# Layer 0 of a two-layer AdaLN network: the remainder of the second normalisation computed by VectorE instead of GpSimd

## Chip, cores and metric

One core of a Trainium2 chip runs the whole program. The metric is the device time of one execution in microseconds; for the kernel before it is the median of three runs. The profile is of one more execution.

## The reference, cut to what matters

Eight sequences of 256 steps and 512 features go through two layers. Layer 0 is a selective state-space scan followed by a gated feed-forward block with ternary weights; layer 1 is attention followed by a gated feed-forward block. Only layer 0 is touched.

```python
h = _layernorm(x) * (1 + ca) + sa
# scan over the steps: h_t = dA_t * h_{t-1} + dt*B*x ;  y = sum over 16 states of h*C, plus D*x
x = x + ga * _L0_attn_ref(h, ...)
h = _layernorm(x) * (1 + cb) + sb          # the second normalisation
# feed-forward: 1376 inner features
gate = einsum('bsh,ih->bsi', h, Wg) * ag
up   = einsum('bsh,ih->bsi', h, Wu) * au
x = x + gb * einsum('bsi,hi->bsh', silu(gate) * up, Wd) * ad
```

## The kernel before

Features lie on the 128 partitions, in 4 tiles of 128, and the 256 steps lie along the free axis. Each engine has its own program, written by one function `part(step, b, i)` per engine, and `body(bo, bs, bf, bp, part)` calls these in one order for all engines. One body works on four sequences at once: it scans sequence `bs`, runs the feed-forward of `bf` (one behind), ends the feed-forward of `bo` (two behind), and prepares `bp` (one ahead). `whole` runs one body without a feed-forward, one for sequence 0's feed-forward, five in a loop, one for sequence 6's, and a body for sequence 7's feed-forward in which nothing is scanned, and last a short one. There are thus eight places where a feed-forward begins, seven of them in a body that scans. "Body" below is one such call.

A body has eight chunks, `c` = 0 to 7, each of 8 states of one feature tile, as a tile of 128 x 2048. For each chunk:

- ScalarE computes the decays `dA` with eight activations (`decays`, L522).
- VectorE runs the scan over `dA` and `w` in place (L677), makes the input of the next chunk, the product by B (`times_b`, L649, here called the next product), and multiplies the scan's result by C (L683).
- TensorE adds up the states with an identity matrix (`sum_states`, L735).

Between these stand the feed-forward's steps. VectorE adds the residual (`x1`, L690), ScalarE takes the statistics, GpSimd takes the power -1/2 (L492), ScalarE normalises, TensorE turns the result over to features (`lift`, L723). In step `h2` ScalarE writes the normalised input twice, as full fp32 (`h2`, which is the memory of `xr`) and rounded (`h2h`), L614, eight activations. The remainder `h2l` = `h2` - `h2h` then makes the product with the ternary weights precise: `gate_up` (L751) multiplies both `h2h` and `h2l` by each weight tile, and its first call waits for `h2_ready`, the signal of the remainder. VectorE ends the gate (L696, L700, the tile `hh`), TensorE projects down (`project_down`, L761), and step `out` (L705, L709) of `bo` writes the result of the feed-forward.

The remainder is made by GpSimd, in the step `h2` of chunk 1:

```python
elif step == "h2":
    wait(pool, h2f_ready, b, 1)
    pool.tensor_tensor(h2l[:], h2, h2h[:].bitcast(F32), ALU.subtract).then_inc(h2_ready.sem, 1)
```

Three tiles of `w` and two of `dA` rotate, and three of `hh`: L700 waits with the signal `down` until TensorE has read the `hh` of three tiles before. Apart from such signals nothing orders the engines; each executes its own list in order. SyncE issues the loads; that of `xr` for the next sequence waits for `h2_ready` too.

Of the kernel before, what the change touches and what calls it, by code (L numbers as in the profile page):

```python
# [6 lines left out]
F32 = mybir.dt.float32  # L7
# [3 lines left out]
ALU = mybir.AluOpType  # L11
# [26 lines left out]
CH = HALF * KT  # L38
# [21 lines left out]
def wait(eng, signal, b, k):  # L60

    eng.wait_ge(signal.sem, signal.at(b, k))
# [209 lines left out]
def layer0(nc, io, scr, w0, flag):  # L272


    with ExitStack() as ctx:
# [44 lines left out]
        h2 = xr[:].rearrange("p a (c t) -> p (a c) t", c=2)  # L320
# [63 lines left out]
        def body(bo, bs, bf, bp, part):  # L384


            for c in range(CH):
                if bs is not None:
                    part("scan", bs, c)
                if c == 0:  # L390
                    if bo is not None:
                        part("keep", bo, 0)
                    if bf is not None:
                        part("gate", bf, 0)
                if c < 2 and bo is not None:
                    part("inner", bo, late + c)
                if c == 1 and bf is not None:
                    part("norm2", bf, 0)
                if c == 2 and bo is not None:
                    part("out", bo, 0)  # L400
                if bf is not None:
                    for m in tiles_of[c][0]:
                        part("inner", bf, m)
                if bs is not None:
                    part("after", bs, c)
                if c == 1 and bo is not None:
                    part("last", bo, 0)
                if bf is not None:
                    if c == 0:
                        part("x1", bf, 0)  # L410
                    if c == 1:
                        part("lift", bf, 0)
                        part("h2", bf, 0)
                    for m in tiles_of[c][1]:
                        part("inner", bf, m)
                if bp is not None:
                    for name, at in inputs:
                        if at == c:
                            part(name, bp, 0)
# [61 lines left out]
        @block.gpsimd  # L481
        def _(pool):
            pool.memset(mhalf[:], -0.5).then_inc(set_up.sem, 1)
            pool.memset(eps[:], EPS).then_inc(set_up.sem, 1)
            pool.memset(minus_one[:], -1.0).then_inc(set_up.sem, 1)

            pool.memset(dA[:, :, :, 0:1], 0.0).then_inc(set_up.sem, 1)
            pool.wait_ge(set_up.sem, 4)

            def rsqrt(b, j, ve, rs):  # L490
                wait(pool, ve_ready[j], b, 1)
                pool.tensor_tensor(rs[:], ve[:], mhalf[:], ALU.pow).then_inc(rs_ready[j].sem, 1)  # L492

            def part(step, b, i):
                if step == "stats1":
                    rsqrt(b, 0, ve1, rs1)
                elif step == "x1":
                    rsqrt(b, 1, ve2, rs2)
                elif step == "h2":
                    wait(pool, h2f_ready, b, 1)  # L500
                    pool.tensor_tensor(h2l[:], h2, h2h[:].bitcast(F32), ALU.subtract).then_inc(h2_ready.sem, 1)  # L501

            whole(pool, part)

# [122 lines left out]
        @block.vector  # L627
        def _(dve):
            for s in (hh_ready, scanned, w_ready, x2_ready):
                dve.sem_inc(s.sem, s.ahead)  # L630
            dve.wait_ge(const_in.sem, 80)
            dve.wait_ge(set_up.sem, 5)

            a0, a1 = vecs[:, 2 * KT:2 * KT + MI], vecs[:, 2 * KT + MI:2 * KT + 2 * MI]
            dve.tensor_scalar(a0, a0, 0.5, None, ALU.mult).then_inc(set_up.sem, 1)
            dve.wait_ge(set_up.sem, 6)
            dve.tensor_tensor(a1, a1, a0, ALU.mult).then_inc(set_up.sem, 1)
            dve.wait_ge(set_up.sem, 7)

            def times_b(b, c):  # L640
                h, k, s = c // KT, c % KT, c % WR
                if k == 0:
                    wait(dve, bc_in[h], b, 32)

                if c >= WR:
                    wait(dve, summed, b, c + 1 - WR)
                else:
                    before(dve, summed, b, slot_before(c) + 1)
                dve.tensor_tensor(w[:, s], dtx[:, k].unsqueeze(1).broadcast_to([P, NH, T]), Bb[:, h],  # L649
                                  ALU.mult).then_inc(b_ready.sem, 1)  # L650

            def part(step, b, i):
                if step == "log":
                    wait(dve, u_ready, b, 1)
                    dve.scalar_tensor_tensor(e[:], u[:], -1.0, e[:], ALU.add, ALU.subtract).then_inc(c_ready.sem, 1)
                    wait(dve, c_ready, b, 1)
                    dve.tensor_tensor(zr[:], zr[:], e[:], ALU.subtract).then_inc(zc_ready.sem, 1)
                elif step == "dt":

                    wait(dve, l_ready, b, 1)  # L660
                    wait(dve, zc_ready, b, 1)
                    before(dve, dA_ready, b, CH)
                    dve.scalar_tensor_tensor(dt[:], ln, ln_one[:, 0:1], zr[:], ALU.subtract, ALU.add  # L663
                                             ).then_inc(dt_ready.sem, 1)
                    wait(dve, dt_ready, b, 1)
                    wait(dve, h_ready, b, 1)
                    before(dve, b_ready, b, CH)
                    dve.tensor_tensor(dtx[:], dt[:], hT[:], ALU.mult).then_inc(dtx_ready.sem, 1)
                elif step == "first":
                    wait(dve, dtx_ready, b, 1)  # L670
                    times_b(b, 0)
                elif step == "scan":
                    s = i % WR
                    wait(dve, dA_ready, b, i + 1)
                    wait(dve, b_ready, b, i + 1)
                    ws = w[:, s].rearrange("p n t -> p (n t)")
                    dve.tensor_tensor_scan(ws, dA[:, i % DR].rearrange("p n t -> p (n t)"), ws, 0.0,  # L677
                                           ALU.mult, ALU.add).then_inc(scanned.sem, 1)
                    if i + 1 < CH:
                        times_b(b, i + 1)  # L680
                elif step == "after":
                    wait(dve, scanned, b, i + 1)
                    dve.tensor_tensor(w[:, i % WR], w[:, i % WR], Cb[:, i // KT], ALU.mult  # L683
                                      ).then_inc(w_ready.sem, 1)
                elif step == "x1":
                    wait(dve, xr_in, b, 16)
                    dve.wait_ge(kept.sem, kept.at(b, 0))
                    wait(dve, yT_ps, b, 1)
                    for t in range(TT):
                        ins = dve.scalar_tensor_tensor(x1[:, t], xr[:, t], 1.0, tp[:, t], ALU.mult, ALU.add,  # L690
                                                       accum_out=sum2[:, t:t + 1])
                    ins.then_inc(x1_ready.sem, 1)
                elif step == "inner":
                    r, s = rows_of(i), i % GR
                    wait(dve, sg_ready, b, i + 1)
                    dve.scalar_tensor_tensor(sg[0:r, s], sg[0:r, s], 1.0, gu[0:r, s, 0, :],  # L696
                                             ALU.add, ALU.mult).then_inc(q_ready.sem, 1)
                    wait(dve, q_ready, b, i + 1)
                    wait(dve, down, b, max(i + 1 - HR, 0))
                    dve.scalar_tensor_tensor(hh[0:r, i % HR], gu[0:r, s, 1, :], au(i, r), sg[0:r, s],  # L700
                                             ALU.mult, ALU.mult).then_inc(hh_ready.sem, 1)
                elif step == "out":
                    wait(dve, rowG_in, b, 16)
                    wait(dve, down, b, MI)
                    dve.tensor_tensor(op[:], op[:], rowG[:].unsqueeze(1).broadcast_to([P, TT, D]),  # L705
                                      ALU.mult).then_inc(og_ready.sem, 1)
                    wait(dve, og_ready, b, 1)
                    wait(dve, kept, b, 1)
                    dve.tensor_tensor(xo[:], xo[:], op[:], ALU.add).then_inc(x2_ready.sem, 1)  # L709

            whole(dve, part)

        @block.tensor
# [888 lines left out]
```

## Time and profile before

| | |
|---|---|
| median of 3 runs | 1696.11 us |
| lowest and highest | 1693.97, 1702.22 us |
| profiled execution: its time, its span | 1698.29, 1696.5 us |
| TensorE, VectorE, ScalarE, GpSimd busy in the span | 80%, 67%, 42%, 16% |
| mean granted TensorE clock in the span | 0.901 |

The span is the time from the first to the last instruction. Times in the rows count from its start. In the rows PE is TensorE, PEld its weight load, DVE VectorE, ACT ScalarE, POOL GpSimd, SP SyncE; a name such as l_w is the tile `w` of a layer. The seven scanning bodies with a feed-forward begin about every 92 us between 204 and 829 us.

### The profile page before, as it was taken

The numbers are of one execution on the slowest core, as the hardware profiler recorded it, in microseconds if no ns is written. First come the engines' busy times: TensorE is split into PE (matmuls) and PEld (weight loads), VectorE is DVE, ScalarE is ACT, GpSimd is POOL, SyncE is SP. The second block draws the span as 40 slices with busy tenths as digits, with TensorE's granted clock in tenths as the row PEclk, the third lists the DMA queues.
The fourth block names the chain that finished last, engine by engine and source line by source line (L and its number), as shares of the span: only waits on it lengthen the run. The fifth ranks groups of instructions, "written<-read, shape, count | busy, mean of one in ns | idle before, by whom it ended". The sixth has DMA issues, their size and how long they took to land. (4 is left out here: it accounts for less than half of the span.)

```text
span 1696.5 us, 23847 instructions
## 1 busy us (share of the span) xinstructions
PE 1361.6 (80%) x9154; PEld 1019.5 (60%) x9154; DVE 1135.8 (67%) x1036; ACT 720.5 (42%) x1483; POOL 270.3 (16%) x303
## 2 busy tenths in 40 slices
PE   5626689898989798988793177899999999999896
PEld 1215466666767576766562155767767676777565
DVE  4549999999999999999524435545464646454522
ACT  2276475646565656554312213242424242424141
POOL 0000000001010101000002121323232323232112
PEclk9758899998999999999995678999999999999897
DMA  9431111210211211210004726251434343424210
GB/s 377 149 125 51 63 70 63 82 62 32 86 57 50 93 50 62 81 50 32 19 1 153 163 51 138 55 131 53 112 70 107 72 112 66 111 52 114 44 41 19
DMA packets 62025, 140.78 MB, mean 83 GB/s; under 512 B 14416, under 2 KB 32336, under 8 KB 53776
## 3 DMA queue, kind: packets, MB, share of 16 engines
q1 hardware_dynamic: 61968, 140.00, 28.7%
q8 instruction: 38, 0.62, 0.2%
q14 instruction: 19, 0.16, 0.0%
HBM read 113.76 MB, written 25.69 MB: 82 GB/s over the span
## 5 line engine op out<-in xcount | busy, mean ns | idle before, releaser
L677 DVE TENSOR_TENSOR_SCAN l_w<-l_dA,l_w 128x2048 f32<-128x2048 f32 x64 | 282.8, 4418 | 10.2 <-ACT l_dA L522 9.4
L735 PE MATMUL ys<-l_w,l_ident 128*128 128x256 f32 x1024 | 243.1, 392 | 33.5 <-DVE l_w L683 33.5
L735 PEld LDWEIGHTS ys<-l_w,l_ident 128*128 128x128 f32 x1024 | 199.7, 197 | 79.2 <-DVE l_w L683 38.8
L751 PE MATMUL gu<-l_h2h,w 128*128 128x256 f32 (+1 forms) x704 | 202.3, 321 | 48.3 <-POOL l_h2l L501 31.9
L522 ACT ACTIVATE l_dA<-l_dt,l_A 128x255 f32<-128x255 f32 x512 | 210.5, 500 | 36.4 <-DVE l_dt L663 34.5
L751 PE MATMUL gu<-l_h2l,w 128*128 128x256 f32 (+1 forms) x704 | 185.2, 297 | 0.0
L751 PEld LDWEIGHTS gu<-l_h2h,w 128*128 128x128 f32 (+1 forms) x704 | 143.4, 204 | 63.5 <-issue 28.6
L761 PE MATMUL op<-w,l_hh 128*128 128x512 f32 (+1 forms) x352 | 166.6, 601 | 8.5 <-DVE l_hh L700 8.5
L1312 DVE TENSOR_REDUCE l_nm<-l_bank 128x6 f32<-128x768 f32 x128 | 118.2, 953 | 77.0 <-PE l_bank L1407 76.0
L649 DVE TENSOR_TENSOR l_w<-l_dtx,l_Bb 128x2048 f32<-128x2048 f32 x64 | 159.9, 2499 | 0.0
L751 PEld LDWEIGHTS gu<-l_h2l,w 128*128 128x128 f32 (+1 forms) x704 | 143.5, 204 | 5.8 <-issue 5.3
L683 DVE TENSOR_TENSOR l_w<-l_w,l_Cb 128x2048 f32<-128x2048 f32 x64 | 146.0, 2282 | 0.0
L492 POOL TENSOR_TENSOR l_rs<-l_ve,l_mhalf 128x2 f32<-128x2 f32 x16 | 29.9, 1868 | 651.1 <-ACT l_ve L534 651.1
L1231 ACT ACTIVATE l_work<-l_bank 128x768 f32<-128x768 f32 x128 | 96.9, 809 | 74.6 <-PE l_bank L1429 74.6
L1326 DVE RECIPROCAL l_fh<-l_tp 128x256 f32<-128x256 f32 x32 | 56.2, 1758 | 80.0 <-PE l_tp L1448 80.0
L1386 PE MATMUL l_bank<-l_maskb,l_identb 128*128 128x256 bf16 x256 | 52.2, 287 | 69.3 <-DMA l_Ks<-s_qk 40.8
L761 PEld LDWEIGHTS op<-w,l_hh 128*128 128x128 f32 (+1 forms) x352 | 62.7, 193 | 63.0 <-issue 49.2
L1366 PE MATMUL l_bank<-l_h2h,l_wh 128*128 128x256 f32 x256 | 82.0, 320 | 9.9 <-DVE l_nm L1312 6.5
L1366 PE MATMUL l_pv<-l_hh,l_wh 128*128 128x256 f32 x256 | 75.8, 296 | 6.1 <-POOL l_hl L1129 4.3
L1367 PE MATMUL l_bank<-l_h2l,l_wh 128*128 128x256 f32 x256 | 79.5, 311 | 0.0
L1368 PE MATMUL l_bank<-l_h2h,l_wl 128*128 128x256 f32 x256 | 79.3, 310 | 0.0
L622 ACT ACTIVATE l_sg<-gu,l_vecs 128x256 f32<-128x256 f32 (+1 forms) x88 | 41.7, 473 | 83.6 <-PE gu L751 82.1
(194 smaller groups left out, 2655.9 us busy)
## 6 DMA issues: line engine op xcount, KB each, us to landing
l_Bb<-s_bc SPq DMA_DIRECT2D x16, 1024.0 KB, 4.5
l_Cb<-s_bc SPq DMA_DIRECT2D x16, 1024.0 KB, 6.7
wm<-in_wmod SPq DMA_DIRECT2D x6, 2048.0 KB, 13.5
l_Qs<-s_qk SPq DMA_DIRECT2D x96, 128.0 KB, 4.9
l_Ks<-s_qk SPq DMA_DIRECT2D x96, 128.0 KB, 6.8
raw<-in_w SPq DMA_DIRECT2D x8, 1024.0 KB, 12.8
s_qk<-l_rph SPq DMA_DIRECT2D x32, 256.0 KB, 2.2
s_qk<-l_rpl SPq DMA_DIRECT2D x32, 256.0 KB, 2.5
```

The lines of the kernel that those rows point to most:

```text
L522: ins = act.activation(dA[:, s, n, 1:T], dt[:, k, 1:T], ACT.Exp, scale=A[:, k, h * NH + n:h * NH + n + 1])
L649: dve.tensor_tensor(w[:, s], dtx[:, k].unsqueeze(1).broadcast_to([P, NH, T]), Bb[:, h], ALU.mult).then_inc(b_ready.sem, 1)
L677: dve.tensor_tensor_scan(ws, dA[:, i % DR].rearrange("p n t -> p (n t)"), ws, 0.0, ALU.mult, ALU.add).then_inc(scanned.sem, 1)
L683: dve.tensor_tensor(w[:, i % WR], w[:, i % WR], Cb[:, i // KT], ALU.mult).then_inc(w_ready.sem, 1)
L735: ins = pe.matmul(ys[:, k], ident[:], w[:, s, n], start=False, stop=(h == HALF - 1 and k % 2 == 1 and n == NH - 1), skip_group_check=True)
L751: ins = pe.matmul(gu[0:r, s, g, :], wk, hk, start=(k == 0 and part_ is h2h), stop=last)
L761: ins = pe.matmul(op[:, t, :], hh[0:r, s, t * P:(t + 1) * P], w0f[0:r, a:a + D], start=(m == 0), stop=(m == MI - 1))
L1231: act.activation(PT[:, g % PR], bank[:, 2 * (g % 2):2 * (g % 2) + 2, 0:3 * P], ACT.Exp).then_inc(exp_ready.sem, 1)
L1312: dve.tensor_reduce(nm[:, :, :, i].rearrange("p c r -> p r c"), bank[:, 2 * (i % 2):2 * (i % 2) + 2, 0:3 * P] .rearrange("p r (c n) -> p r ...
L1366: pe.matmul(out_, a_h, b_h, start=first, stop=False)
L1367: pe.matmul(out_, a_h, b_l, start=False, stop=False)
L1368: return pe.matmul(out_, a_l, b_h, start=False, stop=last)
```

## The change

`h2l` is computed by the same subtraction on VectorE, in a new step "low" at chunk 2. To place it, the next product is split from the step "scan" into a step "next", and "low" is called between the two. The step "h2" of GpSimd is gone; GpSimd keeps only the powers in layer 0. Nothing else differs: the same signals are waited for and given.

```diff
@@ body
                 if bs is not None:
                     part("scan", bs, c)
+                if c == 2 and bf is not None:
+                    part("low", bf, 0)
+                if bs is not None:
+                    part("next", bs, c)
                 if c == 0:
@@ gpsimd
-                elif step == "h2":
-                    wait(pool, h2f_ready, b, 1)
-                    pool.tensor_tensor(h2l[:], h2, h2h[:].bitcast(F32), ALU.subtract).then_inc(h2_ready.sem, 1)
@@ vector
-                    if i + 1 < CH:
-                        times_b(b, i + 1)
+                elif step == "next" and i + 1 < CH:
+                    times_b(b, i + 1)
+                elif step == "low":
+                    wait(dve, h2f_ready, b, 1)
+                    dve.tensor_tensor(h2l[:], h2, h2h[:].bitcast(F32), ALU.subtract).then_inc(h2_ready.sem, 1)
```

Line numbers of the changed kernel: from ScalarE's program to the scan they are one higher (L522 becomes L523, L649 L650, L677 L678), behind the new step four higher (L683 L687, L700 L704, L751 L755); GpSimd's power is at L496.

VectorE's list in the loop's body, chunk 2, before (the scan is listed as SCALAR_TENSOR_TENSOR; L62 is arithmetic on registers):

```order
L683 TENSOR_TENSOR l_w<-l_w,l_Cb 128x2048
L677 SCALAR_TENSOR_TENSOR l_w<-l_dA,l_w 128x2048
L649 TENSOR_TENSOR l_w<-l_dtx,l_Bb 128x2048
L62 ISA
L62 REGISTER_ALU
L705 TENSOR_TENSOR op<-op,l_rowG 128x1024
L709 TENSOR_TENSOR l_xo<-l_xo,op 128x1024
```

The same place in the changed kernel:

```order
L687 TENSOR_TENSOR l_w<-l_w,l_Cb 128x2048
L678 SCALAR_TENSOR_TENSOR l_w<-l_dA,l_w 128x2048
L684 TENSOR_TENSOR l_h2l<-l_xr,l_h2h 128x1024
L650 TENSOR_TENSOR l_w<-l_dtx,l_Bb 128x2048
L62 ISA
L62 REGISTER_ALU
L709 TENSOR_TENSOR op<-op,l_rowG 128x1024
L713 TENSOR_TENSOR l_xo<-l_xo,op 128x1024
```

One instruction stands newly between the scan of chunk 2 and the next product; the rest keeps its order.

In the body for sequence 7's feed-forward, where nothing is scanned, VectorE's list before:

```order
L700 SCALAR_TENSOR_TENSOR l_hh<-gu,l_vecs,l_sg 96x256
L705 TENSOR_TENSOR op<-op,l_rowG 128x1024
L709 TENSOR_TENSOR l_xo<-l_xo,op 128x1024
L696 SCALAR_TENSOR_TENSOR l_sg<-l_sg,gu 128x256
L700 SCALAR_TENSOR_TENSOR l_hh<-gu,l_vecs,l_sg 128x256
```

And changed:

```order
L704 SCALAR_TENSOR_TENSOR l_hh<-gu,l_vecs,l_sg 96x256
L684 TENSOR_TENSOR l_h2l<-l_xr,l_h2h 128x1024
L709 TENSOR_TENSOR op<-op,l_rowG 128x1024
L713 TENSOR_TENSOR l_xo<-l_xo,op 128x1024
L700 SCALAR_TENSOR_TENSOR l_sg<-l_sg,gu 128x256
```

Here the remainder stands ahead of the two instructions of `out` for sequence 6, which are behind its wait now.

## Rows read from the trace of the kernel before

**Rows 1.** The page: busy shares of the whole span, and VectorE in 40 slices.

```profile
PE 1361.6 (80%) x9154; PEld 1019.5 (60%) x9154; DVE 1135.8 (67%) x1036; ACT 720.5 (42%) x1483; POOL 270.3 (16%) x303
DVE  4549999999999999999524435545464646454522
```

**Rows 2.** Stretches from remainder to remainder; VectorE's busy time and instructions, clock, DMA.

```profile
305.38:396.81 91.43, 89.34 (x57) 0.96 0.18 67
396.81:489.30 92.49, 89.39 (x57) 0.94 0.18 66
```

**Rows 3.** Groups of VectorE's instructions from 200 to 829 us, costliest first.

```profile
L677 DVE TENSOR_TENSOR_SCAN l_w<-l_dA,l_w 128x2048 f32<-128x2048 f32 x55 | 243.0, 4418 | 10.0 <-ACT l_dA L522 9.4
L700 DVE SCALAR_TENSOR_TENSOR l_hh<-gu,l_vecs,l_sg 128x256 f32<-128x256 f32 (+1 forms) x75 | 36.3, 484 | 6.1 <-PE op L761 3.2
```

**Rows 4.** Order of time, VectorE around chunk 2 of one body: start, duration, instruction.

```profile
393.14 4.43 DVE L677 TENSOR_TENSOR_SCAN l_w<-l_dA,l_w 128x2048 f32<-128x2048 f32 x1 [1.40 <-ACT l_dA L522]
397.48 4.37 DVE L649 TENSOR_TENSOR l_w<-l_dtx,l_Bb 128x2048 f32<-128x2048 f32 x1
401.78 1.22 DVE L705 TENSOR_TENSOR op<-op,l_rowG 128x1024 f32<-128x1024 f32 x1
403.03 1.22 DVE L709 TENSOR_TENSOR l_xo<-l_xo,op 128x1024 f32<-128x1024 f32 x1
404.17 2.29 DVE L683 TENSOR_TENSOR l_w<-l_w,l_Cb 128x2048 f32<-128x2048 f32 x1
...
411.65 2.27 DVE L649 TENSOR_TENSOR l_w<-l_dtx,l_Bb 128x2048 f32<-128x2048 f32 x1
413.83 0.41 DVE L696 SCALAR_TENSOR_TENSOR l_sg<-l_sg,gu 128x256 f32<-128x256 f32 x1
```

**Rows 5.** Order of time, GpSimd: a remainder, the one least late, and the last.

```profile
396.81 2.90 POOL L501 TENSOR_TENSOR l_h2l<-l_xr,l_h2h 128x1024 fp32r<-128x1024 f32 x1 [7.56 <-ACT l_h2h L614]
...
765.14 2.52 POOL L501 TENSOR_TENSOR l_h2l<-l_xr,l_h2h 128x1024 fp32r<-128x1024 f32 x1 [9.33 <-ACT l_h2h L614]
...
843.52 2.34 POOL L501 TENSOR_TENSOR l_h2l<-l_xr,l_h2h 128x1024 fp32r<-128x1024 f32 x1 [9.18 <-ACT l_h2h L614]
```

**Rows 6.** All next products of the kernel, by their line: minimum, median, maximum in ns.

```profile
L649 DVE TENSOR_TENSOR l_w<-l_dtx,l_Bb x64: 2264/2267/4377, 114.8 to 810.7; 128x2048 f32<-128x2048 f32 x64
```

**Rows 7.** The same from the page's costliest groups: busy in us, mean ns.

```profile
L649 DVE TENSOR_TENSOR l_w<-l_dtx,l_Bb 128x2048 f32<-128x2048 f32 x64 | 159.9, 2499 | 0.0
```

**Rows 8.** A subtraction of this shape and rounding on VectorE, in layer 1.

```profile
L1289 DVE TENSOR_TENSOR l_wl<-l_xr,l_wh x3: 1218/1221/1226, 915.2 to 953.8; 128x1024 fp32r<-128x1024 f32 x3
```

**Rows 9.** Order of time, ScalarE in the same body: decays, then the two writings' first and last.

```profile
389.83 3.28 ACT L522 ACTIVATE l_dA<-l_dt,l_A 128x255 f32<-128x255 f32 x8
393.01 0.55 ACT L614 ACTIVATE l_xr<-tp,l_colB 128x256 f32<-128x256 f32 x1
...
396.16 0.57 ACT L614 ACTIVATE l_h2h<-tp,l_colB 128x256 fp32r<-128x256 f32 x1
```

**Rows 10.** Order of time, VectorE: the scan of chunk 2 in the last scanning body.

```profile
761.10 4.42 DVE L677 TENSOR_TENSOR_SCAN l_w<-l_dA,l_w 128x2048 f32<-128x2048 f32 x1 [0.55 <-ACT l_dA L522]
```

**Rows 11.** Order of time, TensorE where the feed-forward begins, in this and the last body.

```profile
399.84 0.57 PE L751 MATMUL gu<-l_h2h,w 128*128 128x256 f32 x1 [3.92 <-POOL l_h2l L501]
...
845.91 0.58 PE L751 MATMUL gu<-l_h2h,w 128*128 128x256 f32 x1 [6.27 <-POOL l_h2l L501]
```

**Rows 12.** Order of time, VectorE: a wait for TensorE later in the body.

```profile
428.56 0.48 DVE L700 SCALAR_TENSOR_TENSOR l_hh<-gu,l_vecs,l_sg 128x256 f32<-128x256 f32 x1 [0.79 <-PE op L761]
```

**Rows 13.** Stretches of 3 us: busy PE, PEld, DVE, ACT, POOL, then clock; two bodies.

```profile
416.00:419.00 3.00, 3.00 (x11) 2.05 (x10) 2.96 (x4) 0.00 (x0) 0.00 (x0) 0.52 0.00 0
...
509.00:512.00 3.00, 3.00 (x13) 1.41 (x12) 2.96 (x4) 0.00 (x0) 0.00 (x0) 1.00 0.00 0
```

**Rows 14.** Order of time, VectorE in the body without a scan.

```profile
838.87 1.23 DVE L705 TENSOR_TENSOR op<-op,l_rowG 128x1024 f32<-128x1024 f32 x1 [3.99 <-PE op L761]
...
850.24 0.42 DVE L696 SCALAR_TENSOR_TENSOR l_sg<-l_sg,gu 128x256 f32<-128x256 f32 x1 [8.87 <-ACT l_sg L622]
```

## The prediction, made before the changed kernel was run

> **What bounds the kernel now.** The page comes first. VectorE is busy 67% of the span, but its 40 slices show nine tenths and more from about 100 us to 800 us, which is layer 0 [rows 1]. TensorE leads over the whole span at 80%, yet that is mostly layer 1, which this change doesn't touch. So the question is what one microsecond of VectorE's list is worth in layer 0.
>
> The stretches from one remainder to the next answer it. One body takes 91.43 or 92.49 us, and VectorE is busy for 89.34 and 89.39 of them [rows 2]. The four such stretches from 305.38 to 673.10 alternate between the two lengths. What is left is told by the groups of VectorE's instructions: the scans lost 9.4 us waiting for ScalarE's decays, and the end of the gate 3.2 us waiting for TensorE's down projection [rows 3]. The first is 1.40 us in a body, before the scan of chunk 2 [rows 4]. It hangs on VectorE itself: ScalarE begins its statistics when VectorE has added the residual, and works on without a gap until these decays. If VectorE comes earlier, the wait comes earlier with it and keeps its length. VectorE therefore bounds layer 0, and from the scan of chunk 2 on, each microsecond taken out of its list shortens the body by about as much.
>
> Then the place itself. After that scan stands the next product, and it took 4.37 us here [rows 4]. Of 64 such products the median is 2.267 us, the longest 4.377 [rows 6]. How many are long can be worked out from the group's busy time: 64 x 2.267 = 145.1, the group shows 159.9 [rows 7], and 14.8 / 2.11 is 7.0. Seven is the number of scanning bodies with a feed-forward. The timeline shows what is beside them: GpSimd's remainder begins at 396.81 and lasts 2.90, to 399.71 [rows 5]. The product ends at 397.48 + 4.37 = 401.85, which is 2.14 after GpSimd's end, and that is nearly the whole of a product by itself. It didn't run slowly, it stood still until GpSimd had finished. So the remainder costs VectorE already, while it is not in its list.
>
> The Trainium skill has this as a rule: in "SBUF — State Buffer", section "Who interferes with whom", a VectorE instruction with two inputs in SBUF and a GpSimd instruction that reads SBUF exclude each other, and the one that begins first holds the port until it ends. Both here are such instructions. A share of bandwidth in place of a lock would leave some of GpSimd's work to overlap; the row shows none, and the sum below goes by the row.
>
> **The change part by part.**
>
> *Taken away: GpSimd's remainder, 8 times.* In seven bodies the product gets its usual length. I count from start to start, since VectorE's instructions overlap at their ends: 401.78 - 397.48 = 4.30 before, and 413.83 - 411.65 = 2.18 for an undisturbed product [rows 4]. That frees 2.12 us.
>
> *Added: the subtraction on VectorE.* Before is no such instruction in layer 0, but layer 1 has its like: a subtraction of 128 x 1024 with a rounded result, 1.221 us [rows 8]. From start to start the second instruction of `out`, of equal shape and length, takes 404.17 - 403.03 = 1.14 [rows 4]. Bounds are these two, 1.14 and 1.22; I take 1.14, since the product behind it doesn't wait for its result, as the product by C doesn't for that of `out`. Net for a body: 2.12 - 1.14 = 0.98 us; for seven 6.9 (6.3 by the other bound).
>
> *The new wait.* VectorE now waits for `h2h`. Behind it in its list are the next product, `out`, and the product by C, for which TensorE's sums wait. GpSimd began at 396.81 on the same signal [rows 5], and the scan ends at 393.14 + 4.43 = 397.57 [rows 4]: `h2h` is there 0.76 us before VectorE can use it. This margin isn't luck. The scan is released by the decays, and the eight writings stand right behind these on ScalarE, from 393.01 to 396.16 + 0.57 = 396.73 [rows 9]: 3.72 us against 4.43 of the scan, both from the same moment. The least margin is in the last scanning body, 761.10 + 4.42 = 765.52 against 765.14 [rows 5, 10], still 0.38. I put the wait at nothing. If that cover failed, each microsecond of lateness would cost 7 us.
>
> *TensorE's start.* With the subtraction at 397.48 and its end 1.22 later, `h2l` is there at 398.70 and not at 399.71. TensorE stood idle 3.92 us for it [rows 11], so its stop shrinks by 1.0; the gate's first tile and the load of the next residual input, which have the same signal, come earlier by as much, in step with VectorE. No gain of its own, and none of VectorE's gain is held back.
>
> *The body without a scan.* From 843.52 to 845.91 TensorE waits for GpSimd, alone now and 2.34 us long [rows 5, 11]. Here the start of the feed-forward is on the path, since TensorE bounds the tail. The subtraction takes 1.22 in its place: gain 1.12. `out` of sequence 6, at 838.87 before [rows 14], falls behind the wait, and so some 5.7 us later, to about 844.7; it ends by 847.2. The projection that needs its result space comes only behind four gate tiles, and VectorE's own next work is at 850.24, or 849.1 once the tail is 1.1 earlier, so 1.9 us remain and I cost it at nothing. If that cover were gone, it would be 2.4 us once.
>
> *GpSimd's powers* remain where they are; ScalarE doesn't wait for them in the scanning bodies.
>
> The sum is 6.9 + 1.1 = 8.0 us. Against the profiled execution, 1698.3 us with a span of 1696.5, that gives 1690.3; that execution was 2.2 above the median of the runs. From 1696.1 it gives **1688.1 us**, 0.47% less. A difference of about 0.5% (8.5 us) is what a measurement of this kernel can tell from no change, so the forecast is just inside it.
>
> **What a rule says against it.** By the rows, a saturated engine takes on 1.14 us of work and loses 2.12 of standing still. Without the second number the seven bodies would cost 8.0 us more, the tail would give 1.1, and the sum would be +6.9. The Trainium skill, "Perfetto Trace Analysis", section "Optimizing Scalar/DVE Operations", advises to move work off a saturated VectorE, to GpSimd even, but warns that between these two it might not help because they share a port. By the advice this change goes the wrong way; by its warning and the 4.37 us row it doesn't.
>
> **The rivals.**
>
> *The clock of TensorE decides the size.* In one body the clock granted at 416 to 419 was 0.52, in the next body at the same place 1.00 [rows 13]. The second is the upper of its two levels, 2.4 GHz, the first nearly the lower, 1.2 GHz. Where it was low, the down projection came late and VectorE waited 0.79 us [rows 12] and 0.30 once more; that is the whole difference between 91.4 and 92.5, and three bodies had it, 3.2 us in sum [rows 3]. TensorE now stops for 2.9 us in place of 3.9 before. If all such dips vanish, the gain is 8.0 + 3.2 = 11.2, time 1685; if the other four bodies get one each, it is 8.0 - 4.3 = 3.7, time 1692. For either speaks only that they come and go already; against either, that nothing in VectorE's or TensorE's order there is changed.
>
> *Not faster, by the subtraction.* The product's stretch isn't GpSimd's but belongs to the place, say to ScalarE's eight writings. Then only costs come: 7 x 1.14 - 1.1 = +6.9, time 1703. Against it: the product ends 2.14 after GpSimd in the row above, and no other product is long. It decides if the product still takes over 3.4 us. ScalarE's writings end at 396.73, before the product starts, so I give it little.
>
> *Slower, by the wait.* `h2h` comes late and VectorE stands. To turn the gain of 8 into a loss of over 8.5, it would have to be 2.4 us late in each body, which is 3.1 later than now. The eight writings would need 6.8 us in place of 3.7. Nothing seen makes them so; time 1705 and more.
>
> *The gain is swallowed.* The body might be held by something that doesn't move with VectorE, the broadcast loads of B and C or the preparation of the next sequence; then time is 1696 to 1693. No row of VectorE's waits names a load in these bodies.
>
> **How the numbers follow.** The forecast with its own spread of 3 us either way (bound of 6.3, one or two dips more or fewer, noise of the median): 0.72. All dips gone or nearly: 0.10. More dips or partly swallowed, gain under 5: 0.13. Stretch stays: 0.03. Late wait: 0.02. The range from 1683.5 to 1693.5 takes in both clock cases but the last, and leaves out about 2 in 10 with noise. Of the forecast's case the gain is over 8.5 in some 4 of 10, so with the dips gone it makes 0.41 faster, 0.56 within 0.5%, and 0.03 slower.
>
> **What would show it.** Right: product behind the subtraction at 2.27 us in all seven bodies; subtraction 1.22 us with no idle time ahead of it but in the last body; first gate product on TensorE after a stop of 2.9 us and not 3.9; bodies of 90.4 and 91.5 us; TensorE's start in the last body 1.1 sooner after the writings. Wrong: an idle time at the subtraction released by ScalarE, a product still over 4 us, or bodies as long as before with the 1 us found again in front of L704 or the scans.

## The result, and the profile after

The changed kernel takes 1686.0 us (median of 6 runs, 1683.7 to 1687.7), the one before 1695.3 in its six. The ratio is 0.9939 with a 95% interval of 0.9924 to 0.9953: 0.6% faster, between 8 and 13 us. The forecast of 1688.1 was 2 us too high. The gain of 0.6% is a little more than the 0.5% at which the prediction draws its line, but the interval reaches down to 0.47% and so holds the forecast too. Measured once more beside other kernels, it gave 1686.1 us and a ratio of 0.9934 (0.9907 to 0.9960).

VectorE around chunk 2 in one body of the changed kernel, in order of time: start, duration, instruction. It answers to [rows 4].

```profile
391.10 4.42 DVE L678 TENSOR_TENSOR_SCAN l_w<-l_dA,l_w 128x2048 f32<-128x2048 f32 x1 [1.40 <-ACT l_dA L523]
395.45 1.20 DVE L684 TENSOR_TENSOR l_h2l<-l_xr,l_h2h 128x1024 fp32r<-128x1024 f32 x1
396.56 2.28 DVE L650 TENSOR_TENSOR l_w<-l_dtx,l_Bb 128x2048 f32<-128x2048 f32 x1
398.76 1.23 DVE L709 TENSOR_TENSOR op<-op,l_rowG 128x1024 f32<-128x1024 f32 x1
```

From the remainder's start to that of the product it is 1.11 us, from there to `out` 2.20. Together 3.31, against 4.30 for the long product alone: 0.99 less. The remainder has no idle time in brackets, so `h2h` was there. The gap of 1.40 before the scan has kept its length, as it hangs on VectorE's own addition of the residual.

All next products of the changed kernel, by their line (minimum, median, maximum in ns), to lay beside [rows 6]; then the remainder by its line, with what its engine waited for:

```profile
L650 DVE TENSOR_TENSOR l_w<-l_dtx,l_Bb x64: 2261/2267/2293, 113.7 to 800.7; 128x2048 f32<-128x2048 f32 x64
```

```profile
L684 DVE TENSOR_TENSOR l_h2l<-l_xr,l_h2h x8: 1199/1200/1226, 216.0 to 833.4; 128x1024 fp32r<-128x1024 f32 x8
its engine sat idle before it (us, times) until:
  ACT l_h2h L615: 8.6, 1
```

Not one of the 64 products is long any more, and of eight remainders only the one in the tail waits for ScalarE. Bodies from remainder to remainder (length, VectorE's busy time, clock, DMAs), where [rows 2] had 91.43 and 92.49:

```profile
304.00:395.45 91.45, 88.36 (x59) 0.96 0.18 67
...
485.90:576.35 90.45, 88.36 (x58) 0.98 0.18 67
```

VectorE is busy 0.98 us less in each, and the two lengths of before are there again, each 1.0 shorter. TensorE where the feed-forward begins, in the same body and in the last one, to lay beside [rows 11]:

```profile
396.78 0.38 PE L755 MATMUL gu<-l_h2h,w 128*128 128x256 f32 x1 [2.90 <-DVE l_h2l L684]
...
834.72 0.58 PE L755 MATMUL gu<-l_h2h,w 128*128 128x256 f32 x1 [5.10 <-DVE l_h2l L684]
```

The stops are 2.90 and 5.10 us, 1.02 and 1.17 shorter than before.

**Where the time went.** The profiled spans are 1696.5 and 1683.5 us: 13.0 less, more than the medians say. Landmarks of three profiles divide this up: the start of chunk 2's scan in the first and in the last of the seven bodies, TensorE's start of the last feed-forward, and VectorE's first memset of layer 1.

| landmark, us | before | changed | changed, run again |
|---|---|---|---|
| first scan of chunk 2 with a feed-forward | 212.80 | 211.70 | 212.50 |
| last scan of chunk 2 | 761.10 | 752.05 | 754.82 |
| last feed-forward begins | 845.91 | 834.72 | 837.48 |
| layer 1 begins | 899.64 | 887.49 | 891.03 |
| end of span | 1696.5 | 1683.5 | 1685.7 |

From the first landmark to the third, which holds all eight remainders, the gain is 10.1 in the first profile (633.11 - 623.02) and 8.1 in the second (633.11 - 624.98). The sum of the forecast for that stretch was 8.0. The 2.0 between the two profiles of one and the same kernel lie in VectorE's wait for the down projection, which the prediction puts down to TensorE's clock: in the first profile one body has this wait, in the second three, as before. The group of VectorE's instructions that ends the gate shows both (the last number is that wait), beside [rows 3]:

```profile
L704 DVE SCALAR_TENSOR_TENSOR l_hh<-gu,l_vecs,l_sg 128x256 f32<-128x256 f32 (+1 forms) x75 | 36.3, 484 | 4.1 <-PE op L765 1.1
```

```profile
L704 DVE SCALAR_TENSOR_TENSOR l_hh<-gu,l_vecs,l_sg 128x256 f32<-128x256 f32 (+1 forms) x75 | 36.3, 484 | 6.1 <-PE op L765 3.2
```

The rest lies where nothing was changed: up to 1.1 us before the first landmark, up to 1.0 from the third to the fourth, and layer 1, which took 796.9 us before, 796.0 and 794.7 in these two. Over all eleven profiles of this study layer 1 lies between 791.2 and 801.9, with the same code.

### The profile page after: what moved, and what is told of

Same layout as the page of the kernel before. It is cut to its first block and busy times, and to the rows that moved or that the text cites. A ratio compares the mean times of both kernels' runs of the same rounds, so it can differ in the third digit from the quotient of the medians.

```text
span 1683.5 us, 23847 instructions
## 1 busy us (share of the span) xinstructions
PE 1359.2 (81%) x9154; PEld 1015.3 (60%) x9154; DVE 1130.0 (67%) x1044; ACT 719.7 (43%) x1483; POOL 248.0 (15%) x295
## 5 line engine op out<-in xcount | busy, mean ns | idle before, releaser
L678 DVE TENSOR_TENSOR_SCAN l_w<-l_dA,l_w 128x2048 f32<-128x2048 f32 x64 | 282.8, 4419 | 10.3 <-ACT l_dA L523 9.4
L739 PE MATMUL ys<-l_w,l_ident 128*128 128x256 f32 x1024 | 248.3, 398 | 32.3 <-DVE l_w L687 32.3
L739 PEld LDWEIGHTS ys<-l_w,l_ident 128*128 128x128 f32 x1024 | 203.5, 201 | 79.5 <-DVE l_w L687 37.6
L755 PE MATMUL gu<-l_h2h,w 128*128 128x256 f32 (+1 forms) x704 | 194.4, 312 | 44.2 <-DVE l_h2l L684 23.7
L523 ACT ACTIVATE l_dA<-l_dt,l_A 128x255 f32<-128x255 f32 x512 | 210.6, 500 | 36.1 <-DVE l_dt L664 34.2
L755 PE MATMUL gu<-l_h2l,w 128*128 128x256 f32 (+1 forms) x704 | 178.1, 290 | 0.0
L755 PEld LDWEIGHTS gu<-l_h2h,w 128*128 128x128 f32 (+1 forms) x704 | 137.0, 195 | 59.4 <-DVE l_hh L704 25.2
L687 DVE TENSOR_TENSOR l_w<-l_w,l_Cb 128x2048 f32<-128x2048 f32 x64 | 146.0, 2282 | 0.0
L650 DVE TENSOR_TENSOR l_w<-l_dtx,l_Bb 128x2048 f32<-128x2048 f32 x64 | 145.3, 2270 | 0.0
L755 PEld LDWEIGHTS gu<-l_h2l,w 128*128 128x128 f32 (+1 forms) x704 | 137.3, 195 | 5.8 <-issue 5.3
L496 POOL TENSOR_TENSOR l_rs<-l_ve,l_mhalf 128x2 f32<-128x2 f32 x16 | 29.8, 1866 | 714.5 <-ACT l_ve L535 714.5
L1371 PE MATMUL l_pv<-l_hl,l_wh 128*128 128x256 f32 x256 | 73.3, 286 | 0.0
```

Of the source, the lines that this page charges most:

```text
L523: ins = act.activation(dA[:, s, n, 1:T], dt[:, k, 1:T], ACT.Exp, scale=A[:, k, h * NH + n:h * NH + n + 1])
L739: ins = pe.matmul(ys[:, k], ident[:], w[:, s, n], start=False, stop=(h == HALF - 1 and k % 2 == 1 and n == NH - 1), skip_group_check=True)
L755: ins = pe.matmul(gu[0:r, s, g, :], wk, hk, start=(k == 0 and part_ is h2h), stop=last)
L1371: pe.matmul(out_, a_h, b_l, start=False, stop=False)
```

## The experiments

Each is an edit of the changed kernel. Times are medians, and ratios are to the kernel before on the same chip.

**1. No remainder at all.** What does the subtraction still cost on VectorE, and is VectorE the bound?

In place of the remainder `h2l` is filled once, at the start, with values that never change. TensorE still multiplies it, so its work is the same, and the feed-forward computes with a wrong remainder.

```diff
...
-        h2f_ready, h2_ready = S("h2f_ready", 1), S("h2_ready", 1)
+        h2f_ready, zeroed = S("h2f_ready", 1), S("zeroed", 0)
+        h2_ready = h2f_ready
...
-                elif step == "low":
-                    wait(dve, h2f_ready, b, 1)
-                    dve.tensor_tensor(h2l[:], h2, h2h[:].bitcast(F32), ALU.subtract).then_inc(h2_ready.sem, 1)
...
```

> The changed kernel without the remainder: h2l is set once at the start to a constant, TensorE and the load of the residual input wait for h2h itself, so VectorE's list is one instruction of 128 x 1024 shorter in each of 8 bodies (the feed-forward then computes with a wrong remainder). My theory, VectorE bounds the scanning bodies: 7 x 1.14 us less there, and in the tail 1.2 us less on the path, so 9.2 us below the changed kernel, about 1677 us. Rival, the gain of the change came from TensorE's earlier start and VectorE has slack: the seven bodies gain nothing from the shorter list, only the tail 1.2 us, about 1685 us.

Measured: 1675.5 us, ratio 0.9877 (0.9856 to 0.9899), 10.5 below the changed kernel. The products are all short and one follows the scan at once:

```profile
387.87 4.42 DVE L680 TENSOR_TENSOR_SCAN l_w<-l_dA,l_w 128x2048 f32<-128x2048 f32 x1 [1.40 <-ACT l_dA L524]
392.21 2.27 DVE L652 TENSOR_TENSOR l_w<-l_dtx,l_Bb 128x2048 f32<-128x2048 f32 x1
```

The scans of chunk 2 are 89.30 us apart (387.87 to 477.17), against 90.45 in the changed kernel: 1.15 for an instruction of 1.11 from start to start. That is what the bodies must show if VectorE bounds them. It doesn't exclude the rival by itself, that the gain comes from TensorE's earlier start: TensorE waits here for `h2h` alone and starts still earlier, after a stop of 1.06 us in place of 2.90. Experiment 4 separates the two.

**2. A subtraction on GpSimd that nobody needs.** Only the simultaneous reading is put back.

```diff
...
+                elif step == "h2":
+                    before(pool, spared, b, 1)
+                    wait(pool, h2f_ready, b, 1)
+                    pool.tensor_tensor(spare[:], w0f[:, 0:KT * T], w0f[:, KT * T:2 * KT * T], ALU.subtract).then_inc(spared.sem, 1)
...
```

> The changed kernel, and on GpSimd, where the remainder stood before, a subtraction of the same size of two constant stretches of SBUF into a spare tile that nobody reads; nothing waits for it. My theory, the lock between two readers of SBUF: in each of seven bodies the subtraction of VectorE or the product behind it stands still for about 2.1 us, and in the tail up to 2.3 us once, so 15 to 17 us above the changed kernel, 1701 to 1703 us. Rival, the long product came from ScalarE's writings or the place: no change, 1686 us.

Measured: 1700.4 us, ratio 1.0022 (1.0008 to 1.0036), 14.4 above the changed kernel. The whole gain is gone and a little more. VectorE in one body, then GpSimd in the same:

```profile
396.10 4.42 DVE L684 TENSOR_TENSOR_SCAN l_w<-l_dA,l_w 128x2048 f32<-128x2048 f32 x1 [1.40 <-ACT l_dA L529]
400.44 3.31 DVE L690 TENSOR_TENSOR l_h2l<-l_xr,l_h2h 128x1024 fp32r<-128x1024 f32 x1
403.68 2.28 DVE L656 TENSOR_TENSOR l_w<-l_dtx,l_Bb 128x2048 f32<-128x2048 f32 x1
```

```profile
399.83 2.84 POOL L508 TENSOR_TENSOR l_spare<-w 128x1024 f32<-128x1024 f32 x1 [7.61 <-ACT l_h2h L621]
```

Now it is the remainder that is 2.11 us too long, and the product behind it is short. GpSimd ends at 402.67; the remainder ends at 403.75, 1.08 later, nearly its own length. The two instructions start on the same signal, that of `h2h`, but share no tile, and neither waits for the other. What stands still is whatever VectorE has next. The stretch goes with GpSimd and not with the place or with ScalarE. All seven remainders in scanning bodies take 3.31 us: 7 x 2.11 = 14.8, close to the 14.4 measured.

The expectation had up to 2.3 us more for the last body, and they didn't come. There VectorE begins its remainder at 849.97, 0.11 us ahead of GpSimd, and it takes its usual 1.23; GpSimd's subtraction takes 3.35 in place of some 2.3. In the scanning bodies GpSimd was the first, since it could begin while VectorE was still in its scan. Which of the two stands still is decided by the order in which they begin.

**3. Work of GpSimd that only writes.** The same place, with a memset of the spare tile behind a product of 128 x 2 that takes the wait.

```diff
...
+                    pool.tensor_tensor(tiny[:], mhalf[:], mhalf[:], ALU.mult)
+                    pool.memset(spare[:], 0.0).then_inc(spared.sem, 1)
...
```

> The same with a memset of the spare 128 x 1024 tile on GpSimd in place of the subtraction, behind a product of 128 x 2 that takes the wait: work of GpSimd at the same time that only writes SBUF. If only reading conflicts, VectorE's instructions keep 1.20 and 2.27 us and the time is that of the changed kernel, 1686 us. Rival, any GpSimd instruction that touches SBUF stops VectorE: seven times the memset's length, 7 to 15 us more, 1693 to 1701 us.

Measured: 1686.0 us, ratio 0.9936 (0.9919 to 0.9953), that of the changed kernel. VectorE's remainder, and GpSimd at the same time:

```profile
395.52 1.20 DVE L691 TENSOR_TENSOR l_h2l<-l_xr,l_h2h 128x1024 fp32r<-128x1024 f32 x1
```

```profile
395.53 0.95 POOL L509 MEMSET l_spare<- 128x1024 f32 x1
```

The memset runs from 395.53 to 396.48, all of it inside the remainder, and costs nothing. So writing alone doesn't exclude. The plain difference is that the subtraction reads SBUF and the memset doesn't, though it does no arithmetic either, and this run doesn't separate the two. The Trainium skill puts it down to the reading, in "SBUF — State Buffer", section "Who interferes with whom": two SBUF inputs on VectorE conflict with a GpSimd instruction that reads SBUF, not with one that only writes it. Experiments 2 and 3 agree with both halves.

**4. The remainder behind the next product.** The same work for VectorE, TensorE 2.2 us later.

```diff
-                if c == 2 and bf is not None:
-                    part("low", bf, 0)
                 if bs is not None:
                     part("next", bs, c)
+                if c == 2 and bf is not None:
+                    part("low", bf, 0)
```

> The remainder on VectorE, but behind the next product and not ahead of it: VectorE's list has the same work, TensorE's feed-forward begins 2.2 us later than in the changed kernel, 1.2 later than in the one before. My theory: the seven bodies are as in the changed kernel, the tail too, time 1686 us with up to 2 us either way from the clock of TensorE. Rival, TensorE's start is on the path: 7 x 2.2 = 15 us more, 1701 us; a part of it if its start matters through the gate.

Measured: 1688.7 us, ratio 0.9950 (0.9930 to 0.9970). The interval holds the changed kernel's ratio, and the profile says where 2 to 3 us could lie. TensorE where the feed-forward begins, then VectorE's scans of chunk 2 on both sides of it:

```profile
401.79 0.57 PE L755 MATMUL gu<-l_h2h,w 128*128 128x256 f32 x1 [5.10 <-DVE l_h2l L684]
```

```profile
393.92 4.42 DVE L678 TENSOR_TENSOR_SCAN l_w<-l_dA,l_w 128x2048 f32<-128x2048 f32 x1 [1.40 <-ACT l_dA L523]
...
484.37 4.42 DVE L678 TENSOR_TENSOR_SCAN l_w<-l_dA,l_w 128x2048 f32<-128x2048 f32 x1 [1.40 <-ACT l_dA L523]
```

TensorE stopped for 5.10 us, against 2.90 in the changed kernel and 3.92 in the one before. Still the steady bodies, those without a wait for the down projection, are 90.45 us (393.92 to 484.37), as in the changed kernel and 1.0 shorter than before the change. So the gain in these bodies is VectorE's, and not that of TensorE's earlier start. The first body, which has no `out` to fill the time, got a wait of 2.17 us at the gate, and two bodies had the wait for the down projection. So TensorE's start as early as in the changed kernel is worth about 2 us in one body, and nothing in the others.

**5. The remainder ahead of the scan.** The wait without its cover.

```diff
+                if c == 2 and bf is not None:
+                    part("low", bf, 0)
                 if bs is not None:
                     part("scan", bs, c)
-                if c == 2 and bf is not None:
-                    part("low", bf, 0)
```

> The remainder on VectorE ahead of the scan of chunk 2: the same work, but the wait for h2h loses its cover. My theory, the wait is free only because the scan of 4.42 us and ScalarE's eight writings of 3.7 us start at the same moment: VectorE stands 3.6 us more before the remainder in each of seven bodies, so about 25 us above the changed kernel, 1711 us; a little less where ScalarE's next decays no longer wait. Rival, VectorE catches up later in the body because other waits absorb it: under 10 us more, below 1696 us.

Measured: 1715.0 us, ratio 1.0114 (1.0077 to 1.0150), 29 us above the changed kernel. The steady bodies are 94.06 us (401.23 to 495.29), 3.61 more than 90.45, as expected; 7 x 3.6 = 25 of the 29 us. The rest isn't in these bodies; layer 1, at 801.9 us, was the longest of all profiles here.

```profile
401.23 1.23 DVE L684 TENSOR_TENSOR l_h2l<-l_xr,l_h2h 128x1024 fp32r<-128x1024 f32 x1 [5.01 <-ACT l_h2h L615]
402.37 4.42 DVE L678 TENSOR_TENSOR_SCAN l_w<-l_dA,l_w 128x2048 f32<-128x2048 f32 x1
```

The gap of 1.40 for the decays has become 5.01 for `h2h`. The place of the subtraction decides between a ratio of 0.994 and one of 1.011.

**6 to 8. Closing the gap of 1.40 us.** Since VectorE bounds the bodies, the wait for the decays of chunk 2 is the next thing to take. Three edits were tried, with two new orders of ScalarE's work. In the sixth the first statistics of the next sequence go behind the writings:

```diff
-        inputs = (("stats1", 0), ("norm1", 1), ...
+        inputs = (("stats1", 1), ("norm1", 1), ...
```

> The changed kernel with the first statistics of the next sequence taken in chunk 1, behind ScalarE's writings, and not in chunk 0: 3.3 us of ScalarE's work no longer stand ahead of the decays of chunk 2, for which VectorE waits 1.40 us in six bodies and 0.55 in one. If VectorE bounds the bodies this gap closes: 9 us below the changed kernel, 1677 us, unless the decays of chunk 3 then come late because ScalarE waits for GpSimd's power there. Rival, the gap only moves to chunk 3 or to the remainder: 1684 to 1690 us.

Measured: 1697.8 us, ratio 0.9995 (0.9978 to 1.0013). That is 21 us above the 1677 expected, and above the rival's 1684 to 1690 too, by waits that I had not counted. ScalarE in one body:

```profile
390.25 0.48 ACT L540 ACTIVATE l_mr<-l_rs,l_off 128x1 f32<-128x1 f32 x2 [2.37 <-POOL l_rs L496]
```

The statistics had covered the time in which ScalarE would wait for GpSimd's power -1/2. This instruction of 128 x 2 takes GpSimd 2.62 us there, and 0.69 when VectorE is idle (at 823.62 in the changed kernel), probably because the scan holds it up (see the last section). VectorE's gap shrank from 1.40 to 0.54 only, and the late statistics pushed the gate's first activation: a new wait of 1.59 us in five bodies and one of 3.99 in the first. Less what the gap gave back this is some 7 us. Four bodies had the wait for the down projection, where the changed kernel had one or three.

In the seventh and eighth, ScalarE computes the decays of chunk 2 ahead of the second normalisation. The remainder stands behind the next product in the seventh, ahead of it in the eighth.

```diff
-                if c == 1 and bf is not None:
-                    part("norm2", bf, 0)
...
                     if c == 1:
+                        part("norm2", bf, 0)
                         part("lift", bf, 0)
```

> The remainder on VectorE behind the next product, as in the fourth experiment, and ScalarE's decays of chunk 2 ahead of its second normalisation. The decays then come 1.9 us earlier and the gap of 1.40 us before the scan of chunk 2 closes in six bodies, of 0.55 in one; h2h comes 1.2 us later, which the product hides; the first gate tile just fits. If VectorE bounds the bodies: 9 us less than the fourth experiment, less up to 2 for a later gate in the first body, about 1679 us, below the changed kernel. Rival, the gap moves to the gate's first tile, since TensorE starts later against VectorE: 1686 to 1689 us.

> The same order on ScalarE with the remainder ahead of the next product, as in the changed kernel. The scan of chunk 2 begins 1.4 us earlier and h2h comes 1.2 us later, so the margin of 0.76 us turns into a wait of about 1.8 us at the remainder: the gap is moved, not closed. 7 x (1.4 - 1.8) = 3 us above the changed kernel, 1686 to 1690 us. Rival, the wait at the remainder shortens a later one, and the time is that of the run beside it, 1679 us.

Measured: the seventh 1683.5 us, ratio 0.9914 (0.9885 to 0.9942), 4 us above its expectation; the eighth 1693.6 us, ratio 0.9990 (0.9971 to 1.0008), which is above the range of 1686 to 1690. VectorE in the seventh, then the remainder in the eighth:

```profile
480.53 4.41 DVE L677 TENSOR_TENSOR_SCAN l_w<-l_dA,l_w 128x2048 f32<-128x2048 f32 x1
484.86 2.26 DVE L649 TENSOR_TENSOR l_w<-l_dtx,l_Bb 128x2048 f32<-128x2048 f32 x1
487.05 1.21 DVE L683 TENSOR_TENSOR l_h2l<-l_xr,l_h2h 128x1024 fp32r<-128x1024 f32 x1
```

```profile
398.32 1.23 DVE L683 TENSOR_TENSOR l_h2l<-l_xr,l_h2h 128x1024 fp32r<-128x1024 f32 x1 [2.08 <-ACT l_h2h L614]
```

In the seventh no scan of chunk 2 waits any more. Two remainders do, 1.12 us in the first body and 0.78 in the third, and the gate of the first body waits 2.04. From the fourth on nothing is idle, and the bodies take 88.95 us (487.05 to 576.00), 1.5 less than 90.45. In the last body the remainder begins at 828.77, against 833.44 in the changed kernel and 836.25 in the fourth experiment: 4.7 and 7.5 earlier. The expectation had 9 against the fourth experiment, and the two waits at the remainder, 1.9 together, are a part of what is missing. But layer 1 then took 797.6 in this profile, and the medians are only 2.5 us apart, with intervals that overlap; that the seventh is faster than the changed kernel is shown for layer 0 in the profile, and not for the whole. The eighth shows once more what a lost margin costs: in five bodies the wait of 1.40 became one of 2.08, and in the first the wait of 1.88 one of 3.31. Over the seven bodies this is 4.5 us more, where 3 were expected, and four bodies had the wait for the down projection.

**9. The changed kernel again.**

> The changed kernel once more, to see how much of the measured difference comes from the clock of TensorE: if its low stretches fall by chance, the number of bodies in which VectorE waits 1.1 us for the down projection differs from the one in the first profile, while the other differences to the kernel before stay; time 1684 to 1688 us.

Measured: 1686.1 us, with the landmarks and the wait of 3.2 us shown above. The number of bodies with that wait changed from one to three and the rest stayed, as expected.

## Why the prediction came out as it did

*VectorE bounds the scanning bodies.* Right: bodies are about 1.0 shorter, also where TensorE begins later than before the change (experiment 4), and 1.15 shorter again without the subtraction (experiment 1).

*The long product stands still for GpSimd; seven of them, 2.12 us each.* Right: no product is over 2.293 us after the change, and experiment 2 moves the stretch of 2.11 to another instruction with work that shares nothing but the time.

*The subtraction costs 1.14, between 1.14 and 1.22.* A little less, 1.11 from start to start (396.56 - 395.45), 1.20 in length.

*The wait is free, with 0.76 us of margin, because the scan and the writings start together.* Right: no idle time at it in seven bodies. Experiments 5 and 8 take the cover away, and it costs 3.6 us in a body and a wait of 2.08.

*TensorE begins 1.0 sooner, with no gain of its own.* The stop shrank from 3.92 to 2.90. That it has no gain of its own holds: in experiment 4 the steady bodies are as short with a later start than before. It does keep step with VectorE, as foreseen. In the first body neither kernel waits at the gate (88.92 us from scan to scan before, 87.95 after), and with the later start of experiment 4 a wait of 2.17 us appears there.

*The tail gains 1.12.* Measured 1.17, and `out` found room behind the remainder: VectorE wrote it from 834.58 to 837.06, and its next work came at 838.77. This left 1.7 us of the 1.9 foreseen.

*The clock's rival.* The number of bodies with the down projection's wait was 1 in one profile of the changed kernel and 3 in the other, as in the one before. A shorter stop of TensorE didn't remove them, and these waits differ by 2.1 us in sum between two profiles of one kernel. The prediction kept this as a spread, and it is one. What it doesn't say is that the place of the low clock counts. In the bodies with the wait in the three profiles of the table, a stretch of 3 us that lies between 24 and 33 us behind the start of chunk 2's scan had a granted clock of 0.50 to 0.64, and in the bodies without it all of these 9 us had 1.00. In the changed kernel's first profile the clock was also 0.50 from 496.55 to 499.55, 15 us behind that start, and no wait followed in that body. What decides where it falls is open. The prediction's remark that its range leaves out the last clock case is a slip: 1685 and 1692 both lie in 1683.5 to 1693.5.

*The size.* The sum of 8.0 fits the stretch that it was made for: 8.1 with equal clock waits. The medians differ by 9.3 to 12 us, whichever runs of before are taken, and the interval's end of 8 us just holds the sum. What the other one to four microseconds are isn't settled. The profiles put theirs in the wait for the down projection, the time before the first landmark and layer 1, which by itself moves by several microseconds between profiles; whether the change shifts that on average, no run here can tell. So the mechanism and its size in the bodies are shown, and these further microseconds, which put the measured gain above 0.5% and not just below it as forecast, are not explained.

## What to carry to other kernels

An engine's work can be paid on another engine. A VectorE instruction that takes 4.37 us where its 57 equals take 2.27 is the sign: look who else reads SBUF just then and who of the two began first, and count the excess before calling the offload free. Here 2.12 us of standing still were traded for 1.11 of work. When a step goes onto the engine that bounds the loop, its place matters more than its length: behind the scan its wait is covered, ahead of it the same instruction costs 3.6 us more in each body.

## What else the runs showed

GpSimd's small instructions are held up in the other direction. The power on 128 x 2 takes 0.69 us alone and 2.62 while the scan runs:

```profile
382.34 2.62 POOL L496 TENSOR_TENSOR l_rs<-l_ve,l_mhalf 128x2 f32<-128x2 f32 x1 [86.59 <-ACT l_ve L535]
```

It ends at 384.96, 0.48 us behind the scan that began at 380.06 and ends at 384.48; that the scan held it up is read from this place in time, and no run tests it. This is harmless as long as ScalarE has other work, and cost more than the gap it was meant to close when it hadn't (experiment 6).
